# x issued on ScalarE's queue, SyncE's queue begins with the weights, and the tanh table loaded behind the denominators

## The chip, the cores and the metric

The kernel runs on the 8 cores of one Trainium2 chip, one batch element of 128 tokens by 256 features on each core; no core talks to another. The time is that of the slowest core, in microseconds (us) on the device. The engines of a core are TensorE (PE, with PEld for its weight loads), VectorE (DVE), ScalarE (ACT), GpSimd (POOL) and SyncE (SP); SyncE and ScalarE each have a DMA queue of their own, and both queues are worked off by the same 16 DMA engines of the core.

## What is computed

A decoder layer in fp32: layernorm, attention of 16 heads whose projection weights come as fp4-like codes with a scale for each block of 32 rows; a second layernorm and a WKV recurrence with decay (exponentials, running sums over the tokens, a division); a third layernorm and 8 experts (one shared, 7 gated, the 3 best by a softmax gate) with silu.

```
x = x + attn(layernorm(x))          # q, k, v = ln @ (codes * scales) + b; softmax(q k / sqrt(128)) v @ wo + bo
x = x + wkv(layernorm(x), ctx)      # y = (e1*aa + e2*v) / (e1*bb + e2), over 128 tokens
x = x + moe(layernorm(x))           # silu(x @ w1) * (x @ wg) @ w2, weighted by the gate
```

## The kernel before, in words

The program of each engine is written out by hand, and semaphores order them. The work has three parts.

Attention goes over 4 groups of 4 heads. Each group has four tiles of weights (Q, K, V, O) of 128 x 1024 numbers, 512 KB, that come through `w_st` in the order of `LOADS`, and are multiplied in place by their scales. For the first tiles the scales are spread over the partitions by TensorE: a table `sc_raw` of 64 x 512 is split on ScalarE and VectorE into a high part (L443) and a low part (L542) in `sc`, small matmuls with a 0/1 matrix (`spread`, L901 and L815) put the scales into PSUM banks, and VectorE multiplies (`scale_heads`, L553, for Q and K of group 0; `scale`, L562, for the next ones). Others go through shuffled rows and GpSimd.

x comes in one tile `first` of 128 x 322 numbers, 161 KB, which also holds the small constants (biases, decay, gate weights). Behind it VectorE takes the statistics (L523, L526, L529), GpSimd the reciprocal root (`rstd`, L307), VectorE the normalised `lnx` (L533), and then, in this order on VectorE, the low scale halves (L542), the multiplies L553 for Q, L553 for K, L562 for V, and the key copy `kT` (L596). TensorE begins with `keep_warm(12)`, 12 matmuls on a cleared tile that show as 24 records (L888), then the two transposes of `lnx` (L802), the four small matmuls L901, and the projections (L831).

SyncE issues x, then the weights in the order of `LOADS`, with the 4 small loads of `shuf_rows` behind the third; from the 19th weight load on it waits for a free place. ScalarE issues the scale table, loads the function table with exp and ln, and waits for the scales.

The second part is the WKV recurrence: exponentials on ScalarE, running sums on VectorE, denominators as exp(-ln(.)) on ScalarE (`den_ps`, L480, and `dinv`, L483), `y` on VectorE (L708), and x3 with its transposed, centred form from TensorE (L979, L983). ScalarE copies the transposed x3 (`x3T`, L486; `x3f`, L488).

The third part is the experts. Their order on each engine is a string of steps (`EXPERTS_TENSOR` "U0 U1 U2 T0 U3 D0 T1 ...": U up-projection, T transposes of h, D down-projection). ScalarE's tanh of expert e (`tanh(e)`, L496) waits for its up-projection, the first one also for `half_r` (L717); VectorE forms `h` (L761, L763) and, between experts 0 and 1, the gate. The tanh needs another function table than ln: it is loaded behind `x3f` (L489).

Of the kernel before, what the change touches and what calls it, by code (L numbers as in the profile page):

```python
# [84 lines left out]
def load_of(g, m):  # L85

    return LOADS.index((g, m))
# [10 lines left out]
def decoder_layer(nc, x_in, scales_in, rows, shuf_in, ctx_in, weights, out):  # L98
    with ExitStack() as stack:
        def sb(name, shape, dt=F32):  # L100
            return stack.enter_context(nc.sbuf_tensor(name, shape, dt))
# [4 lines left out]
        def sem(name):  # L106
            return stack.enter_context(nc.semaphore(name))


        def tiles(t):  # L110
            return t.rearrange("p (k c) -> p k c", k=KT)

        first = sb("first", [P, D + C_ALL])
# [73 lines left out]
        x_ld, scales_ld, row_ld, shuf_ld, ctx_ld, rows_clear = (sem(n) for n in (  # L187
            "x_ld", "scales_ld", "row_ld", "shuf_ld", "ctx_ld", "rows_clear"))
# [38 lines left out]
        def stage(i):  # L227

            return w_st[i % STAGE]
# [39 lines left out]

        @block.sync  # L270
        def _(sp):
            sp.dma_start(first[:], x_in).then_inc(x_ld, 16)
            for i in range(FFN + NFFN):

                last = i - STAGE
                if last >= 0:
                    g, m = LOADS[last]
                    if m == Q:
                        sp.wait_ge(q_psum, g + 1)
                    elif m == K:  # L280
                        sp.wait_ge(k_psum, g + 1)
                    elif m == V:
                        sp.wait_ge(v_psum, g + 1)
                    elif m == O:
                        sp.wait_ge(wo_psum, g + 1)
                    else:
                        sp.wait_ge(pool_mul, POOLED.index((g, m - OVER)) + 1)
                sp.dma_start(stage(i)[:], weights[i]).then_inc(w_ld[i % STAGE], 16)
                if i == load_of(0, V):
                    sp.wait_ge(rows_clear, 1)  # L290
                    for b in range(P // BLK):
                        sp.dma_start(shuf_rows[b * BLK:b * BLK + 2 * len(SHUFFLES)], shuf_in[b]).then_inc(shuf_ld, 16)
                elif i == load_of(1, O):
                    sp.dma_start(row[:], rows).then_inc(row_ld, 16)
                elif i == FFN - 1:
                    sp.dma_start(ctx[:], ctx_in).then_inc(ctx_ld, 16)
            sp.wait_ge(out_s, 1)
            sp.dma_start(out, x[:]).then_inc(stored, 16)
            sp.wait_ge(stored, 16)
# [99 lines left out]
        def _(act):  # L399
# [32 lines left out]
            def copy_pT(n):  # L432
                some, _, t, _ = turn(n)
                act.wait_ge(t_psum, n + 1)
                need(act, o_psum, min(n, NG - 1))
                act.copy(pT[:, some], t).then_inc(pT_done, 1)  # L436


            act.dma_start(sc_raw[:], scales_in).then_inc(scales_ld, 16)
            act.preload_act_table_set("natural_log_exp_and_others")  # L440
            act.wait_ge(scales_ld, 16)
# [39 lines left out]
            for ct in range(KT):  # L481
                act.wait_ge(log_s, ct + 1)
                act.activation(dinv[:, ct], den_ps[ct], ACT.Exp, scale=-1.0).then_inc(inv_s, 1)  # L483
            for kt in range(KT):
                act.wait_ge(x3T_psum, kt + 1)
                act.copy(x3T[0][:, kt], x3T_ps[kt]).then_inc(x3_hi, 1)  # L486
            act.wait_ge(x3_lo, KT)
            act.copy(x3f, x3T_both).then_inc(x3_cp, 1)  # L488
            act.preload_act_table_set("exp_and_others")  # L489

            def tanh(e):
                act.wait_ge(up_psum, e + 1)
# [25 lines left out]
        def _(dve):  # L518
# [102 lines left out]
            def outputs(n):  # L621

                some, g, _, o = turn(n)
                dve.wait_ge(o_psum, n + 1)
                need(dve, wo_psum, g - 1)
                at = C_BV + GH * g
                bias = spread_over(cst[:, at + some.start:at + some.stop], S)
                dve.tensor_tensor(oT[g % 2][:, some], o, bias, add).then_inc(o_done, 1)
# [152 lines left out]
        def _(pe):  # L781
# [84 lines left out]
            def attend(n):  # L866
                some, g, _, o = turn(n)
                pe.wait_ge(pT_done, n + 1)
                pe.wait_ge(v_done, g + 1)
                for i in range(some.start, some.stop):  # L870
                    mm = pe.matmul(o[:, i - some.start], v_sb[g % 2][:, i], pT[:, i], start=True, stop=True)  # L871
                mm.then_inc(o_psum, 1)
# [224 lines left out]
```

## Time and profile before

| | us |
|---|---|
| median of 3 runs | 80.3 (80.09 to 80.69) |
| the profiled execution | 80.6 |
| its span, core 6, the slowest | 78.7 |
| spans of the 8 cores | 77.5 to 78.7 |
| TensorE busy on core 6 | 72.4 (92%) |
| VectorE, ScalarE, GpSimd busy | 52.5, 37.5, 55.3 |
| mean from HBM over the span | 218 GB/s |

The granted TensorE clock is 1.000 on all cores. The span runs from the first to the last instruction of a core; the time of the execution has some microseconds around it. Times in the rows below are from the span's start.

### The profile page before, as it was taken

The page shows a single profiled execution, that of the slowest core. Times are in us where ns is not written, and L with a number is a line of the kernel's source. Part 1 is how long each engine was busy: PE and PEld are TensorE (multiplying, and loading weights), DVE is VectorE, ACT ScalarE, POOL GpSimd, SP SyncE. Part 2 cuts the span into 40 slices and gives each one's busy share as a digit, 9 for nine tenths or more (in the row PEclk, how much of TensorE's full clock was granted, in tenths as well). Part 3 has the DMA queues.
Part 4 walks back from the last instruction along what each step waited for, and adds up shares of the span by engine and source line. Part 5 has one row for each costly group of instructions (what it writes and reads, how often), then busy time and mean ns, then how long its engine had stood idle before and what let it go on. Part 6 is the DMA issues. An engine that isn't in the chain of part 4 may idle for free.

```text
span 78.7 us, 1387 instructions; the slowest of 8 cores (77.5 to 78.7 us)
## 1 busy us (share of the span) xinstructions
PE 72.4 (92%) x452; PEld 61.4 (78%) x452; DVE 52.5 (67%) x129; ACT 37.5 (48%) x102; POOL 55.3 (70%) x55
## 2 busy tenths in 40 slices
PE   4998919999999999999999989998999999999960
PEld 4996819778895999869996768987888768888950
DVE  0865057999938979699927972684649894067720
ACT  3423140049318342370229595763499989152500
POOL 6129920009999899996199979979994999995000
PEclk9999999999999999999999999999999999999999
DMA  0968989999999999999999999999300000000001
GB/s 14 320 98 269 315 283 367 329 298 352 331 335 337 368 294 356 341 345 276 352 339 385 314 339 302 296 331 296 121 8 0 0 0 0 0 0 0 0 0 67
DMA packets 5238, 17.27 MB, mean 219 GB/s; under 512 B 632, under 2 KB 1016, under 8 KB 5232
## 3 DMA queue, kind: packets, MB, share of 16 engines
q1 hardware_dynamic: 5152, 17.07, 67.3%
q10 hardware_dynamic: 80, 0.13, 0.5%
q8 instruction: 3, 0.05, 0.2%
q14 instruction: 3, 0.02, 0.1%
HBM read 17.06 MB, written 0.13 MB: 218 GB/s over the span
## 4 chain that ended last, share of the span: by engine, by line
PE 69%; DVE 12%; DMA 12%; issue 2%; SPq 1%; ACT 1%; DVEq 0%
DMA w_st<-weights 12%; PE k_ps L831 10%; PE ws_ps L881 7%; PE bc_ps L795 7%; PE q_ps L831 5%; PE ws_ps L1031 4%; PE v_ps L843 4%; PE t_ps L871 4%; PE k_ps L795 4%; PE ws_ps L795 4%; PE q_ps L795 4%; DVE first L682 3%; PE ws_ps L854 3%; DVE w_st L562 3%; PE bc_ps L888 2%
## 5 line engine op out<-in xcount | busy, mean ns | idle before, releaser
L328 POOL TENSOR_TENSOR w_st<-w_st,shuf 128x512 f32<-128x512 f32 x12 | 15.0, 1275 | 10.2 <-DMA w_st<-weights 7.8
L423 ACT ACTIVATE ws_ps<-ws_ps,nmx 128x128 f32<-128x128 f32 x14 | 4.7, 338 | 10.6 <-DVE nmx L602 10.6
L831 PE MATMUL k_ps<-xnf,w_st 128*128 128x128 f32 x64 | 8.0, 278 | 1.7 <-DVE w_st L553 1.6
L831 PEld LDWEIGHTS q_ps<-xnf,w_st 128*128 128x128 f32 x64 | 7.7, 192 | 2.0 <-issue 2.0
L831 PEld LDWEIGHTS k_ps<-xnf,w_st 128*128 128x128 f32 x64 | 7.5, 192 | 2.3 <-issue 2.0
L570 DVE STREAM_SHUFFLE shuf<-shuf_rows 128x512 f32<-128x512 f32 x12 | 8.6, 732 | 0.0
L831 PE MATMUL q_ps<-xnf,w_st 128*128 128x128 f32 x64 | 7.9, 276 | 0.2 <-DVE w_st L553 0.2
L881 PE MATMUL ws_ps<-w_st,oT 128*128 128x256 f32 x32 | 7.9, 380 | 0.0
L843 PE MATMUL v_ps<-w_st,xnf 128*128 128x512 f32 x16 | 7.7, 593 | 0.0
L335 POOL TENSOR_TENSOR w_st<-w_st 128x1024 f32<-128x1024 f32 x3 | 7.1, 2358 | 0.1
L888 PE MATMUL bc_ps<-y 128*128 128x128 f32 x36 | 6.0, 340 | 1.1 <-DVE y L630 1.1
L888 PEld LDWEIGHTS bc_ps<-y 128*128 128x128 f32 x36 | 5.8, 253 | 1.2 <-DVE y L630 1.1
L881 PEld LDWEIGHTS ws_ps<-w_st,oT 128*128 128x128 f32 x32 | 5.7, 190 | 1.0 <-issue 0.5
L313 POOL TENSOR_TENSOR w_s1l<-w_st,w_s1h 128x1024 fp32r<-128x1024 f32 x2 | 4.8, 2382 | 0.5 <-ACT w_s1h L404 0.5
L313 POOL TENSOR_TENSOR w_s0l<-w_st,w_s0h 128x1024 fp32r<-128x1024 f32 x2 | 4.7, 2366 | 0.0
L436 ACT COPY pT<-t_ps 128x512 f32<-128x512 f32 x3 | 1.8, 585 | 5.8 <-PE t_ps L863 5.8
L854 PEld LDWEIGHTS ws_ps<-kT,qT 128*128 128x128 f32 x28 | 3.7, 191 | 0.9 <-issue 0.8
L414 ACT ACTIVATE qT<-q_ps,bq 128x128 f32<-128x128 f32 x12 | 3.5, 380 | 1.9 <-PE q_ps L831 1.9
L1031 PE MATMUL ws_ps<-w_st,oT 128*128 128x256 f32 x16 | 4.2, 384 | 0.0
L843 PEld LDWEIGHTS v_ps<-w_st,xnf 128*128 128x128 f32 x16 | 2.7, 191 | 1.5 <-issue 1.4
L854 PE MATMUL ws_ps<-kT,qT 128*128 128x128 f32 x28 | 3.8, 277 | 0.0
L871 PE MATMUL t_ps<-pT,v 128*128 128x128 f32 x28 | 3.8, 275 | 0.0
(257 smaller groups left out, 177.2 us busy)
## 6 DMA issues: line engine op xcount, KB each, us to landing
w_st<-weights SPq DMA_DIRECT2D x31, 512.0 KB, 17.4
row<-rows SPq DMA_DIRECT2D x1, 263.0 KB, 20.0
first<-x_in SPq DMA_DIRECT2D x1, 161.0 KB, 2.3
sc_raw<-scales_in ACTq DMA_DIRECT2D x1, 128.0 KB, 2.9
ctx<-ctx_in SPq DMA_DIRECT2D x1, 128.0 KB, 17.4
out<-first SPq DMA_DIRECT2D x1, 128.0 KB, 1.7
shuf_rows<-shuf_in SPq DMA_DIRECT2D x4, 28.0 KB
```

Source lines behind the costliest of these rows:

```text
L313: p = pool.tensor_tensor(lo[:, at], whole(i)[:, at], hi[:, at].bitcast(F32), ALU.subtract)
L328: p = pool.tensor_tensor(half, half, by, ALU.mult)
L335: pool.tensor_tensor(stage(c)[:], stage(c)[:], stage(by)[:], ALU.mult).then_inc(pool_mul, 1)
L570: dve.stream_shuffle(shuf[n % SHUFS][:, k * HALF:(k + 1) * HALF], shuf_rows[:], [2 * n + k] * BLK).then_inc(shuffled, 1)
L795: mm = pe.matmul(out_, l[a], r[b], start=start and n == i == 0, stop=stop and n == len(passes) - 1 and i == len(pairs) - 1)
L831: mm = pe.matmul(ps[:, i * S:(i + 1) * S], w[:, at:at + DH], xnf[:, kt], start=kt == 0, stop=kt == KT - 1)
L843: mm = pe.matmul(v_ps[:], xnf[:, kt], w[:, kt * HALF:(kt + 1) * HALF], start=kt == 0, stop=kt == KT - 1)
L854: mm = pe.matmul(scores_at(g, i), qT[:, i], kT[:, i], start=True, stop=True)
L871: mm = pe.matmul(o[:, i - some.start], v_sb[g % 2][:, i], pT[:, i], start=True, stop=True)
L881: mm = pe.matmul(w_ps[:, 0:D], oT[g % 2][:, i], w[:, at[i]:at[i] + D], start=g == i == 0, stop=g == NG - 1 and i == GH - 1)
L888: pe.matmul(bc_ps[1][:, 0:P], y[:, 0], y[:, 0], start=True, stop=True)
L1031: mm = pe.matmul(w_ps[:, 0:D], hT[e % HS][:, kt], w[:, at:at + D], start=e == kt == 0, stop=False)
```

## The change

The load of x leaves SyncE's program and becomes the first instruction of ScalarE's, ahead of the load of the scale table. SyncE's first instruction is then the first weight load. Apart from that, the load of the table that holds tanh moves from behind the copy of `x3f` to behind the denominators, ahead of the copies of `x3T`. Nothing else changes; line numbers between the first and the second place are one lower.

```
@@ -269,7 +269,6 @@
         @block.sync
         def _(sp):
-            sp.dma_start(first[:], x_in).then_inc(x_ld, 16)
             for i in range(FFN + NFFN):
@@ -436,6 +435,7 @@
                 act.copy(pT[:, some], t).then_inc(pT_done, 1)
+            act.dma_start(first[:], x_in).then_inc(x_ld, 16)
             act.dma_start(sc_raw[:], scales_in).then_inc(scales_ld, 16)
             act.preload_act_table_set("natural_log_exp_and_others")
             act.wait_ge(scales_ld, 16)
@@ -481,12 +481,12 @@
             for ct in range(KT):
                 act.wait_ge(log_s, ct + 1)
                 act.activation(dinv[:, ct], den_ps[ct], ACT.Exp, scale=-1.0).then_inc(inv_s, 1)
+            act.preload_act_table_set("exp_and_others")
             for kt in range(KT):
                 act.wait_ge(x3T_psum, kt + 1)
                 act.copy(x3T[0][:, kt], x3T_ps[kt]).then_inc(x3_hi, 1)
             act.wait_ge(x3_lo, KT)
             act.copy(x3f, x3T_both).then_inc(x3_cp, 1)
-            act.preload_act_table_set("exp_and_others")
```

SyncE at the start of the program, before (`first` is x, `w_st` the weight tiles):

```order
L272 DMA first<-x_in 128x322
L288 DMA w_st<-weights 128x1024 x3
L292 DMA shuf_rows<-shuf_in 14x512 x4
L288 DMA w_st<-weights 128x1024 x12
L294 DMA row<-rows 128x526
```

and with the change:

```order
L287 DMA w_st<-weights 128x1024 x3
L291 DMA shuf_rows<-shuf_in 14x512 x4
L287 DMA w_st<-weights 128x1024 x12
L293 DMA row<-rows 128x526
L287 DMA w_st<-weights 128x1024 x4
```

Every weight load stands one place further ahead. ScalarE at the start of the program, with the change (before, the row of `first` is missing and all others are the same):

```order
L438 DMA first<-x_in 128x322
L439 DMA sc_raw<-scales_in 64x512
L440 ACT_TABLE_LOAD
L443 CAST sc<-sc_raw 64x256 x2
L446 COPY xnf<-k_ps 128x256
```

The table load and the casts stand behind one more DMA issue. ScalarE between the denominators and the first tanh, as a difference (`dinv` are the denominators, `x3Th` the high part of the transposed x3, `pT` the tile under `x3f`):

```order
 L483 ACTIVATE dinv<-t_ps 128x128
 L483 ACTIVATE dinv<-k_ps 128x128
-L486 CAST x3Th<-bc_ps 128x128 x2
-L488 COPY pT<-bc_ps 128x256
-L489 ACT_TABLE_LOAD
+L484 ACT_TABLE_LOAD
+L487 CAST x3Th<-bc_ps 128x128 x2
+L489 COPY pT<-bc_ps 128x256
 L496 ACTIVATE th<-q_ps,half_r 128x256
```

The table load has moved past the three copies of x3, and the tanh stands directly behind the last of them.

## Rows read from the trace of the kernel before

**Rows 1.** Spans and granted TensorE clock of the cores, three of the eight.
```profile
core 0: 78.0 us, clock 1.000
...
core 6: 78.7 us, clock 1.000
core 7: 77.9 us, clock 1.000
```
**Rows 2.** Chain of waits, core 6: start us, length us, what.
```profile
1.69 9.08 DMA w_st<-weights
...
13.76 0.06 DVE kT L596
...
63.31 0.44 PE ws_ps L802 x2
...
65.16 0.22 PE v_ps L802 x2
```
**Rows 3.** Timeline, core 6, start: start us, length us, engine, line, operation, [idle before].
```profile
0.80 0.55 ACTq L439 DMA_DIRECT2D sc_raw<-scales_in  x1
...
0.80 0.37 SPq L272 DMA_DIRECT2D first<-x_in  x1
...
1.22 1.37 SPq L288 DMA_DIRECT2D w_st<-weights  x3
...
3.17 0.43 DVE L523 BATCH_NORM_STATS2 st<-first 128x6 f32<-128x256 f32 x1 [0.24 <-DMA first<-x_in]
...
3.76 0.71 ACT L443 CAST sc<-sc_raw 64x256 fp32r<-64x256 f32 x2 [1.10 <-DMA sc_raw<-scales_in]
...
5.12 0.75 DVE L542 TENSOR_TENSOR sc<-sc_raw,sc 64x256 fp32r<-64x256 f32 x2
...
5.69 0.75 PE L901 MATMUL bc_ps<-sc,spread 128*128 128x256 f32 x4
```
**Rows 4.** Timeline, core 7, VectorE, statistics of x and first multiply.
```profile
4.01 0.43 DVE L523 BATCH_NORM_STATS2 st<-first 128x6 f32<-128x256 f32 x1 [1.09 <-DMA first<-x_in]
...
7.39 1.28 DVE L553 TENSOR_TENSOR w_st<-w_st,bc_ps 128x512 f32<-128x512 f32 x2 [0.67 <-PE bc_ps L901]
```
**Rows 5.** Timeline, core 0, warm-up of TensorE and the same places of VectorE.
```profile
1.12 5.49 PE L888 MATMUL bc_ps<-y 128*128 128x128 f32 x24 [1.12 <-DVE y L630]
...
3.44 0.43 DVE L523 BATCH_NORM_STATS2 st<-first 128x6 f32<-128x256 f32 x1 [0.52 <-DMA first<-x_in]
...
7.75 1.28 DVE L553 TENSOR_TENSOR w_st<-w_st,bc_ps 128x512 f32<-128x512 f32 x2 [1.60 <-PE bc_ps L901]
...
12.96 0.69 DVE L596 TENSOR_TENSOR kT<-k_ps,first 128x512 f32<-128x512 f32 x1 [1.36 <-PE k_ps L831]
```
**Rows 6.** DMA by queue, core 6, 2.5 to 3.0 us (q10 ScalarE's, q1 SyncE's).
```profile
DMA packets 102, 0.18 MB, mean 368 GB/s; under 512 B 23, under 2 KB 34, under 8 KB 102
...
q10 hardware_dynamic: 68, 0.11, 58.9%
q1 hardware_dynamic: 34, 0.08, 57.7%
```
**Rows 7.** Windows, core 6: busy per engine, then clock, DMA share, GB/s.
```profile
4.00:4.50 0.50, 0.50 (x5) 0.50 (x4) 0.00 (x0) 0.47 (x2) 0.42 (x1) 1.00 0.70 66
```
**Rows 8.** Timeline, core 6, from the denominators to the first tanh.
```profile
53.81 0.29 ACT L483 ACTIVATE dinv<-k_ps 128x128 f32<-128x128 f32 x1
...
55.40 0.49 ACT L486 CAST x3Th<-bc_ps 128x128 fp32r<-128x128 f32 x2 [1.31 <-PE bc_ps L979]
...
57.12 1.28 ACT L489 ACT_TABLE_LOAD   x1
...
57.73 0.15 DVE L717 TENSOR_SCALAR half_r<-rstd 128x1 f32<-128x1 f32 x1 [0.42 <-POOL rstd L307]
...
58.42 0.47 ACT L496 ACTIVATE th<-q_ps,half_r 128x256 f32<-128x256 f32 x1
```
**Rows 9.** Waits from 53 to 79 us, core 6: us, times, longest.
```profile
PEld ws_ps L802 <- DVE h L763: 0.4, 1, 0.4
```

More of the change, by code:

```diff
@@ L271, in _ @@
         def _(sp):
-            sp.dma_start(first[:], x_in).then_inc(x_ld, 16)
             for i in range(FFN + NFFN):
@@ L436, in copy_pT @@
                 act.copy(pT[:, some], t).then_inc(pT_done, 1)
+            act.dma_start(first[:], x_in).then_inc(x_ld, 16)
             act.dma_start(sc_raw[:], scales_in).then_inc(scales_ld, 16)
@@ L483, in _ @@
                 act.activation(dinv[:, ct], den_ps[ct], ACT.Exp, scale=-1.0).then_inc(inv_s, 1)
+            act.preload_act_table_set("exp_and_others")
             for kt in range(KT):
@@ L488, in _ @@
             act.copy(x3f, x3T_both).then_inc(x3_cp, 1)
-            act.preload_act_table_set("exp_and_others")
             def tanh(e):
```

## The prediction

> **What bounds the kernel now.** Start with the spans of all cores: they run from 77.5 to 78.7 us, the slowest is core 6, and the time of that execution was 80.6 us, so 1.9 us lie around the span [rows 1]. The median of the runs shown is 80.3 us, so this execution is 0.3 us slow against it; I sum against its own parts and give the result as a time of a typical run, 80.3 us where nothing changes.
>
> Then the chain of waits of core 6 [rows 2]. It is a wait for weights until 10.8 us (the second 512 KB load, the keys' weights, issued at 1.69 us), then vector work and TensorE, and from 14 us on almost only TensorE. The key copy `kT` stands at 13.76 us and the span ends 64.94 us later; on core 0 the same distance is 78.0 - 12.96 = 65.04 us [rows 1, 5]. So each core's time is "when does `kT` of group 0 start" plus 65 us, and everything that the first edit can do is done before that point.
>
> The timelines of the first microseconds show three things that compete for that point. First x: on core 7 it is there at 4.01 us, and the first multiply of the query weights (L553) starts at 7.39 us, 3.38 us later, through batch statistics, the scale halves and TensorE [rows 4]. Second the warm-up matmuls: on core 0 x is there at 3.44 us, which would allow L553 at 6.82 us, but the 24 warm-up records run from 1.12 us for 5.49 us, and L553 starts only at 7.75 us [rows 5]. So x has 0.93 us of slack on core 0 and about none on core 7. Third the weights: core 6 is the one that waits for them [rows 2]. From L553 to `kT` it is 12.96 - 7.75 = 5.21 us on core 0 [rows 5].
>
> **Part one: x moves to ScalarE's queue.** SyncE loses one issue. The three weight issues after it take 1.37 us, 0.46 us each, so every weight issue comes 0.42 us earlier (1.22 to 0.80 us) [rows 3]. ScalarE gains one issue ahead of the scale table. Its one issue took 0.55 us, against 0.37 us on SyncE [rows 3]. The table load behind it and the two scale casts move by about that much. The first cast starts at 3.76 us, its sums are taken by VectorE from 5.12 us on, so half a microsecond there is covered by the statistics of x [rows 3]. If the scales come late beyond that cover, the chain from the cast to the end of the four small matmuls L901 is: half the casts 0.36 us, then 1.32 us from the start of L542 (5.12) to the end of L901 (5.69 + 0.75), 1.7 us in all, so the scales may land 3.38 - 1.7 = 1.7 us behind x before they count [rows 3].
>
> What counts is when x lands. Before, SyncE's queue brings x first and weights only behind it; the only rival of x is the scale table (128 KB). Afterwards 512 KB of weights stand at the head of SyncE's queue at the same instant as the 161 KB of x on ScalarE's. The trace has one stretch with both queues at work: from 2.5 to 3.0 us the queue q10 (ScalarE's) moved 68 packets and q1 34 [rows 6]. So both queues get turns in the same half microsecond; neither waits for the other to be empty. And the order of start counts: x and the scale table were both issued at 0.80 us, and the table, though the smaller, was there 0.59 us after x (3.76 against 3.17 us) [rows 3].
>
> The price of that, from both sides. Below: x is served as if alone, cost 0. Likely: each of the 16 engines takes one packet from each queue in turn; x has 8 rows of each engine's share, and so has the first weight tile, so 161 + 512 = 673 KB pass until x is complete, against 161 + 128 = 289 KB before. The difference, 384 KB, takes 1.04 us at the 368 GB/s of that stretch, and I take 1.2 us since that is the fastest stretch of the start [rows 6]. Above: from 4.0 to 4.5 us core 6 moves only 66 GB/s [rows 7]; if the end of x falls into that hole, or x is queued wholly behind the weights, it costs another 0.6 to 1.2 us, and I take 2.4 us as the end. I take 1.2 us, because rows 6 show turns and not an empty queue.
>
> The Trainium skill bears on this. Its page "DMA: Bandwidth & Descriptors", section "Queues, rings and completion order", says that each DMA engine goes round the queues it has work for, a packet from each, and its section "Issuing engines are not separate DMA queues" that a second issuing engine saves only the time of issuing. The trace agrees as far as it goes, with the 68 and 34 packets side by side; by that rule the edit buys 0.42 us of issue and pays the 384 KB.
>
> With 1.2 us: core 7 ends at 77.9 + 1.2 = 79.1 us; core 0 pays 1.2 - 0.93 = 0.27 and ends at 78.3; core 6 has x at 3.17 + 1.2 = 4.37 us, L553 at 7.75, `kT` at 12.96, still ahead of the 13.76 us that its weights allow, so it stays at 78.7 us [rows 1 to 5]. The weights themselves gain little: what moves ahead of the second load is the same in bytes (x, scales, first load), and the queue is never short of it.
>
> **Part two: the tanh table.** The load takes 1.28 us, and the first tanh follows it at 58.42 us with nothing between [rows 8]. What tanh needs beyond the table, `half_r`, is there at 57.73 + 0.15 = 57.88 us, so tanh gains about 0.5 us [rows 8]. In its new place the load begins where the last denominator ends, 53.81 + 0.29 = 54.10 us, and ends at 55.40 us with its 0.02 us of start; there ScalarE was idle for 1.31 us until 55.40 us, waiting for TensorE [rows 8]. So the cover is exactly as long as the load: the cast L486 may move by 0.02 us, and if the cover were gone all of the 1.28 us would stand before the first expert's matmuls.
>
> Who uses the earlier tanh? TensorE is busy without a gap through the experts, with one place where it is short: the transposes of expert 1 take 0.44 us in the chain, and the same two of the next expert 0.22 us [rows 2]; TensorE's weight loads waited 0.4 us there for `h` of expert 1 [rows 9]. `h` of expert 1 stands behind the gate and expert 0 on VectorE, all of which waits for the first tanh, so it comes 0.5 us earlier and the 0.22 us go. I take 0.2 us as the gain; the bounds are 0 (the excess has another cause) and 0.3 us. The rest of the earlier tanh is wasted on an engine that waits for TensorE anyway.
>
> **Sum.** Slowest core 79.1 - 0.2 = 78.9 us, plus 1.9 us: 80.8 us. In a typical run, where no core waits for its weights as long as core 6, the cores like 7 set the time and the sum is the same, 0.5 us over the median.
>
> **The rivals.**
> One: x isn't hurt (a few small packets slip between the large ones, as the 68 against 34 may also be read [rows 6]), and the weights come 0.42 us earlier. Then core 6 ends at 78.3 and core 0, held by the warm-up, at 78.0; less 0.2 that is 78.1 + 1.9 = 80.0 us, and down to 79.7 us in a typical run. For it: core 6 is bound by weights. Against: bytes, not issue, seem to pace the weights, and x, on the slower to start of the two queues, would have to land as early as before. This is the case on the other side, decided by whether x lands less than 0.5 us later. Chance 0.27.
> Two: x lands 2 to 3 us later, since it falls into the hole at 4 us or stands behind the first weights, and the scales behind it. Core 7: 77.9 + 2.4 - 0.2 + 1.9 = 82.0 us. For it: the 0.59 us by which ScalarE's queue trailed. Chance 0.18.
> Three: the moved table load takes longer than its cover, because ScalarE must first run empty. Then x3 and the first expert come later by the excess; with one more load time, 1.28 us, 80.8 + 1.1 = 81.9 us. Against it: today from the end of the copy ahead of it to the tanh behind it there is only the load, 57.12 to 58.42 us [rows 8]. The skill's page "ScalarE: Activation LUTs", section "What ACT_TABLE_LOAD costs", puts a drain of about 1.38 us on top of 1.283 us; this trace has the 1.28 us and no drain. Chance 0.03.
> The forecast itself, x 0.6 to 1.9 us late with the small gain at the tanh, has 0.50, its own range 80.2 to 81.5 us; 0.02 is left for the rest.
>
> **How the numbers follow.** The predicted time is the forecast's, 80.8 us. The range goes from 79.7 us (rival one) to 82.0 us (upper price of x). A run of three rounds can tell about 1% from no change, 0.8 us. Faster than 79.5 us needs more than rival one gives: 0.06. Slower than 81.1 us: rivals two and three, and somewhat under a third of the forecast's own case: 0.36. Same: 0.58.
>
> **What would show it.** In the profile after: the time at which the batch statistics (L523) start, per core; right if 4.3 to 5.3 us, rival one if under 4.3. L553 then starts 3.4 us behind it, and `kT` 5.2 us behind that. The scale cast should start within 1.7 us of x. The table load should sit from 54.1 to 55.4 us (shifted with the start) with the cast L486 right behind it, and the transposes of expert 1 at 0.22 us in the chain. I am wrong if x lands as before, if weights land earlier by the 0.42 us, or if the warm-up hides the delay on all cores.

## The result and the profile after

| | before | changed |
|---|---|---|
| median, us | 80.5 (80.09 to 81.08, 4 runs) | 86.66 (85.9 to 87.12, 4 runs) |
| ratio | | 1.0758 [1.0703, 1.0814] |
| profiled execution, us | 80.6 | 87.12 |
| span of the slowest core, us | 78.7 | 84.9 |

The change costs 7.6%, 6.2 us. The forecast was 80.8 us, with 82.0 us as its upper end. Medians here are over all executions, while ratios and their intervals leave out those in which some cores ran disturbed and longer, and every profiled execution is an undisturbed one but that of `e10` (84.0 us), of which only the start is read. The spans of the cores, with their granted TensorE clock, against [rows 1]:

```profile
core 0: 82.9 us, clock 0.976
...
core 6: 84.9 us, clock 0.940
core 7: 82.1 us, clock 0.978
```

Over the eight cores the spans are 4.2 to 6.3 us longer, and the mean granted clock is below one on all of them. Both come from the start. The timeline of core 6 over its first 21 us, against [rows 3]:

```profile
0.80 1.32 SPq L287 DMA_DIRECT2D w_st<-weights  x3
0.81 0.39 ACTq L438 DMA_DIRECT2D first<-x_in  x1
...
1.12 4.29 PE L888 MATMUL bc_ps<-y 128*128 128x128 f32 x24 [1.12 <-DVE y L630]
1.23 0.52 ACTq L439 DMA_DIRECT2D sc_raw<-scales_in  x1
...
7.32 0.43 DVE L523 BATCH_NORM_STATS2 st<-first 128x6 f32<-128x256 f32 x1 [4.38 <-DMA first<-x_in]
...
9.39 0.66 PE L802 MATMUL k_ps<-ident,lnx 128*128 128x128 f32 x2 [3.98 <-DVE lnx L533]
10.76 0.71 ACT L443 CAST sc<-sc_raw 64x256 fp32r<-64x256 f32 x2 [7.70 <-DMA sc_raw<-scales_in]
...
11.76 1.19 PE L901 MATMUL bc_ps<-sc,spread 128*128 128x256 f32 x4 [1.71 <-DVE sc L542]
...
13.07 1.29 DVE L553 TENSOR_TENSOR w_st<-w_st,bc_ps 128x512 f32<-128x512 f32 x2 [1.12 <-PE bc_ps L901]
...
14.46 3.46 PE L831 MATMUL q_ps<-xnf,w_st 128*128 128x128 f32 x16
...
20.27 0.69 DVE L596 TENSOR_TENSOR kT<-k_ps,first 128x512 f32<-128x512 f32 x1 [3.52 <-PE k_ps L831]
```

Read it in this order. x was there at 3.17 us and is now there at 7.32 us. The scale table was there at 3.76 us and is now there at 10.76 us. The warm-up matmuls (L888) end at 5.41 us, so TensorE stands still for 3.98 us, does two transposes, and stands still again. The query matmuls L831, 16 of them, then take 3.46 us; in the kernel before, on the same core, they took 2.02 us:

```profile
7.55 2.02 PE L831 MATMUL q_ps<-xnf,w_st 128*128 128x128 f32 x16 [0.21 <-DVE w_st L553]
```

The four small matmuls L901 take 1.19 us where they took 0.75 us. Five of the cores, and the mean over all eight (L553 is the multiply of the query weights, the first of its kind):

| core | x, before | x, after | scales, before | scales, after | L553, after | kT, before | kT, after |
|---|---|---|---|---|---|---|---|
| 0 | 3.44 | 7.19 | 3.88 | 10.12 | 12.43 | 12.96 | 18.28 |
| 3 | 3.37 | 5.57 | 3.82 | 8.94 | 11.25 | 12.51 | 18.51 |
| 4 | 3.76 | 5.43 | 4.06 | 10.21 | 12.52 | 12.98 | 19.48 |
| 6 | 3.17 | 7.32 | 3.76 | 10.76 | 13.07 | 13.76 | 20.27 |
| 7 | 4.01 | 5.59 | 4.50 | 9.10 | 11.27 | 12.61 | 17.44 |
| mean of 8 | 3.62 | 6.52 | 4.12 | 10.04 | 12.33 | 12.87 | 18.92 |

L553 starts 2.31 us behind the scales on seven cores and 2.17 us on the eighth, while its distance to x runs from 5.2 to 7.1 us. So it is the scale table, which the prediction had covered, that releases the query weights. The chain of waits of core 6 says the same, against [rows 2], where it hung on a weight load:

```profile
1.23 9.51 DMA sc_raw<-scales_in
10.76 0.41 ACT sc L443
...
68.88 0.86 PE ws_ps L1031 x4
69.74 0.22 PE ws_ps L802 x2
```

Its last line belongs to part two: the transposes of expert 1, 0.44 us before, take 0.22 us. From `kT` to the end of the span it is 84.9 - 20.27 = 64.6 us, against 64.9 us before.

The windows of core 6 (busy per engine, then clock, DMA share, GB/s) show the clock:

```profile
5.00:10.00 5.00, 1.02 (x6) 0.50 (x4) 1.18 (x4) 0.00 (x0) 0.56 (x1) 0.74 0.96 271
10.00:15.00 5.00, 3.29 (x12) 2.88 (x12) 2.69 (x6) 1.42 (x6) 2.81 (x8) 0.50 1.02 317
15.00:20.00 5.00, 5.00 (x34) 4.92 (x33) 1.75 (x3) 1.22 (x5) 1.43 (x3) 0.74 0.99 325
```

TensorE was busy for 1.02 of the 5 us from 5 to 10 us, and from 10 to 15 us it was granted 0.50, which is 1.2 GHz. Before, the clock was 1.00 throughout. It isn't the wait for x alone that does this: on cores 3, 4 and 7, where x was there by 5.6 us, the two transposes L802 still took 0.41 us (0.66 us at the lower clock on core 6), and only after the wait for the scales did the query matmuls take 3.51, 3.21 and 2.42 us.

### The profile page after: what moved, and what is told of

Its sections match the earlier page's. It is cut to its first block, busy times and chain, and to the rows that moved or that the text cites. A ratio compares the mean times of both kernels' runs of the same rounds, so it can differ in the third digit from the quotient of the medians.

```text
span 84.9 us, 1387 instructions; the slowest of 8 cores (82.1 to 84.9 us)
## 1 busy us (share of the span) xinstructions
PE 74.6 (88%) x452; PEld 64.0 (75%) x452; DVE 52.3 (62%) x129; ACT 37.4 (44%) x102; POOL 55.4 (65%) x55
## 4 chain that ended last, share of the span: by engine, by line
PE 71%; DMA 11%; DVE 11%; issue 2%; ACT 1%; ACTq 0%; DVEq 0%
DMA sc_raw<-scales_in 11%; PE k_ps L831 9%; PE q_ps L831 8%; PE ws_ps L881 7%; PE bc_ps L795 7%; PE ws_ps L1031 4%; PE v_ps L843 4%; PE t_ps L871 4%; PE k_ps L795 3%; PE ws_ps L795 3%; PE q_ps L795 3%; DVE first L682 3%; PE ws_ps L854 3%; DVE w_st L562 3%; PE bc_ps L888 2%
## 5 line engine op out<-in xcount | busy, mean ns | idle before, releaser
L327 POOL TENSOR_TENSOR w_st<-w_st,shuf 128x512 f32<-128x512 f32 x12 | 15.1, 1277 | 10.6 <-DVE shuf L570 10.5
L831 PEld LDWEIGHTS q_ps<-xnf,w_st 128*128 128x128 f32 x64 | 9.4, 226 | 1.6 <-issue 1.4
L422 ACT ACTIVATE ws_ps<-ws_ps,nmx 128x128 f32<-128x128 f32 x14 | 4.8, 339 | 10.3 <-DVE nmx L602 8.8
L831 PE MATMUL q_ps<-xnf,w_st 128*128 128x128 f32 x64 | 9.3, 308 | 0.0
L831 PE MATMUL k_ps<-xnf,w_st 128*128 128x128 f32 x64 | 7.9, 277 | 0.2 <-DVE w_st L562 0.2
L831 PEld LDWEIGHTS k_ps<-xnf,w_st 128*128 128x128 f32 x64 | 7.5, 192 | 0.5 <-DVE w_st L562 0.4
L888 PE MATMUL bc_ps<-y 128*128 128x128 f32 x36 | 5.8, 330 | 1.1 <-DVE y L630 1.1
L888 PEld LDWEIGHTS bc_ps<-y 128*128 128x128 f32 x36 | 5.6, 243 | 1.2 <-DVE y L630 1.1
L596 DVE TENSOR_TENSOR kT<-k_ps,first 128x512 f32<-128x512 f32 x4 | 2.8, 688 | 4.0 <-PE k_ps L831 4.0
L306 POOL TENSOR_TENSOR rstd<-veps,mhalf 128x1 f32<-128x1 f32 x2 | 1.1, 568 | 6.1 <-DVE veps L529 6.0
L802 PE MATMUL k_ps<-ident,lnx 128*128 128x128 f32 x2 | 0.7, 434 | 4.0 <-DVE lnx L533 4.0
```

The lines of the kernel that those rows point to most:

```text
L327: p = pool.tensor_tensor(half, half, by, ALU.mult)
L422: a = act.activation(at, at, ACT.Exp, bias=nmx[:, i:i + 1], accum_out=rsum[:, i:i + 1])
L831: mm = pe.matmul(ps[:, i * S:(i + 1) * S], w[:, at:at + DH], xnf[:, kt], start=kt == 0, stop=kt == KT - 1)
L888: pe.matmul(bc_ps[1][:, 0:P], y[:, 0], y[:, 0], start=True, stop=True)
```

## The experiments

The theory after the result: x and the scales are both late because two small loads on ScalarE's queue share the DMA engines with a 512 KB load that was issued on the other queue at the same instant, and the lower clock is what follows from TensorE's idle time. The rivals were that ScalarE's queue is slow whatever stands beside it, that the moved table load has a part in the loss, that the size of the weights' packets decides, and that x alone, or the scales alone, carry it. Runs of `e1` to `e4` shared one set of runs of the kernel before (81.0 us), those of `e5` and `e7` to `e9` another (80.75 us), and the last three a third (81.32 us).

**One part at a time.** `e1` has the queue change alone, `e2` the table alone.

`e1` against the change:

```
                 act.activation(dinv[:, ct], den_ps[ct], ACT.Exp, scale=-1.0).then_inc(inv_s, 1)
-            act.preload_act_table_set("exp_and_others")
...
             act.copy(x3f, x3T_both).then_inc(x3_cp, 1)
+            act.preload_act_table_set("exp_and_others")
```

`e2` against the kernel before:

```
                 act.activation(dinv[:, ct], den_ps[ct], ACT.Exp, scale=-1.0).then_inc(inv_s, 1)
+            act.preload_act_table_set("exp_and_others")
...
             act.copy(x3f, x3T_both).then_inc(x3_cp, 1)
-            act.preload_act_table_set("exp_and_others")
```

> Only x on ScalarE's queue; the tanh table stays where it was. Theory (the queue change alone costs the 6 us, the table move gives 0.3 us back): 86.9 us, first key copy to end of span 65 us again, x landing at 5.6 to 7.3 us and the scales at 9 to 11 us. Rival (the table move has a part in the loss): 80.5 to 85 us.

> Only the tanh table moved; x on SyncE's queue as before. Theory: 0.3 to 0.4 us faster, 80.1 to 80.2 us, with the transposes of expert 1 at 0.22 us in the chain and the table load ending within 0.02 us of the cast behind it. Rival (what came back between the key copy and the end is the other start's doing): 80.5 us, no change.

`e1` took 87.23 us, 1.0765 [1.0682, 1.0849]: the whole loss. `e2` took 80.73 us, against 81.0 us for its own runs of the kernel before: 0.9947 [0.990, 0.9994], a gain of half a per cent that its interval just separates from nothing, and the best ratio of all versions. Where it comes from is read in the two chains of waits, first of `e1` (core 0), then of `e2` (core 7), at the first two experts:

```profile
69.26 0.93 PE ws_ps L1031 x4
70.19 0.02 issue
70.21 0.44 PE ws_ps L802 x2
```
```profile
62.94 0.86 PE ws_ps L1031 x4
63.80 0.22 PE ws_ps L802 x2
```

From 1.39 to 1.08 us, so 0.31 us; the kernel before has 1.40 us there on core 6. ScalarE's timeline of `e2`, core 7, shows the load in its cover:

```profile
54.40 0.28 ACT L483 ACTIVATE dinv<-k_ps 128x128 f32<-128x128 f32 x1
54.70 1.28 ACT L484 ACT_TABLE_LOAD   x1
56.00 0.49 ACT L487 CAST x3Th<-bc_ps 128x128 fp32r<-128x128 f32 x2
...
58.58 0.47 ACT L496 ACTIVATE th<-q_ps,half_r 128x256 f32<-128x256 f32 x1 [0.88 <-DVE half_r L717]
```

The load takes 1.28 us and the cast stands 0.02 us behind it. The tanh now waits for `half_r` and no longer for the table. The Trainium skill's page "ScalarE: Activation LUTs", section "What ACT_TABLE_LOAD costs", adds a drain of about 1.38 us to each change of set; here there is none to see, on either side of the load, so the measurement decides against it for this place.

**Which queue is beside which load.** `e3` keeps the change but lets SyncE wait for x before its first weight load. `e7` keeps x on ScalarE's queue and puts the scales at the head of SyncE's. `e8` puts both on SyncE's queue, x first, with the table moved.

`e3` against the change:

```
         def _(sp):
+            sp.wait_ge(x_ld, 16)
             for i in range(FFN + NFFN):
```

`e7` against the change (in `e8` the line stands behind the load of x, which is back in SyncE's program):

```
         def _(sp):
+            sp.dma_start(sc_raw[:], scales_in).then_inc(scales_ld, 16)
             for i in range(FFN + NFFN):
...
-            act.dma_start(sc_raw[:], scales_in).then_inc(scales_ld, 16)
```

> As the change, but SyncE waits for x to have landed before its first weight load. Theory (x is late because its packets take turns with 4 KB weight packets): x lands at 3 to 3.5 us although it is on ScalarE's queue, the scales within 1 us of it; the weights then come 2.5 us later than before and set the time, about 82 to 83 us. Rival (ScalarE's queue itself is slow): x lands at 5.5 us or later also with nothing beside it.

> As the change, but the scale table leads SyncE's queue ahead of the weights, x stays on ScalarE's. Theory (what stands beside x in the other queue sets its landing): scales at 4 to 5 us, x at 5 to 6.5 us since only 4 of its 8 turns are shared with large packets, and with x 3.4 us ahead of the first multiply 82.5 to 84 us. Rival (x alone on ScalarE's queue lands as late as with the change): x at 5.4 to 7.6 us and 84 to 85 us.

> x, then the scale table, then the weights, all on SyncE's queue, and the tanh table behind the denominators. Theory (order in one queue keeps small loads ahead of the weights; weights are paced by bytes, not by their issue 0.4 us later): x at 3.2 to 3.8 us, scales at 3.7 to 4.4 us, 80.2 us, as with the moved table alone. Rival (two queues are needed to start both at once; the weights' issue counts): weights 0.4 us later, 80.9 us.

| | ratio | x there, us | scales there, us | kT, us |
|---|---|---|---|---|
| e3 | 1.0274 [1.0185, 1.0363] | 3.0 to 3.6 | 5.0 to 6.3 | 13.0 to 15.1 |
| e7 | 0.9999 [0.9958, 1.0041] | 3.3 to 4.0 | 3.7 to 4.6 | 12.7 to 14.3 |
| e8 | 1.0029 [0.9979, 1.0078] | 2.9 to 3.5 | 4.7 to 5.4 | 12.0 to 14.0 |

`e7` settles the first rival: x on ScalarE's queue lands as it did on SyncE's when the load that starts beside it is the 128 KB of scales. The queue isn't the cause. `e7` alone doesn't tell whether it is the company or the order: its first weight load is issued at 1.41 us, so x has 0.6 us of lead over the weights (`e10` below separates them). The expectation of `e7` missed, x at 5 to 6.5 us and 82.5 to 84 us: the weights that came 0.6 us behind x did not hold it. `e3` cures x, but its weights are issued from 3.0 us on, and the slowest core (3) waits for them. Its timeline, at the multiply of the key weights and at `kT`:

```profile
11.71 1.28 DVE L554 TENSOR_TENSOR w_st<-w_st,ws_ps 128x512 f32<-128x512 f32 x2 [2.52 <-DMA w_st<-weights]
...
15.07 0.68 DVE L597 TENSOR_TENSOR kT<-k_ps,first 128x512 f32<-128x512 f32 x1
```

So a cure must not cost the weights 2 us. The scales of `e3` came 1.7 to 3.1 us behind x and not within the 1 us expected (the last section comes back to that). In `e8` the scales are 0.8 us later in the mean than before, and L553 waits for its weights on seven cores and never starts less than 2.1 us behind the scales, so they don't hold it. `e7` and `e8` both have the moved table, whose gain alone is 0.5% (`e2`, 0.9947): against that they are 0.5 and 0.8% slower, with intervals that just overlap. Their weights are issued at 1.41 and 1.81 us and not at 1.22 us, which fits the rival that `e8` named (weights later, 80.9 us) better than its theory (80.2 us); no run isolates it.

**What a head start is worth.** `e10` lets SyncE wait for a memset of GpSimd that ends at 1.61 us, so that its weights are issued at 1.63 us and not at 0.80 us. No transfer is awaited.

```
         def _(sp):
+            sp.wait_ge(rows_clear, 1)
             for i in range(FFN + NFFN):
```

> The change, but SyncE waits for the clearing of shuf_rows on GpSimd (L340, 1.08 + 0.53 = 1.61 us on core 6 of the changed kernel) before its first weight load, so the weights are issued at about 1.65 us instead of 0.80, behind both small loads on ScalarE's queue (0.81 and 1.23). Theory (the small loads lose because the packets of a 512 KB load are already queued when theirs arrive; whoever is first is served first): x lands at 3.2 to 4 us, the scales, whose packets start some 0.6 us behind x's and so about level with the weights, at 4.5 to 6.5 us, and the time is 80.5 to 82.5 us. Rival (ScalarE's queue loses to SyncE's in any order of arrival, because the engines take turns between queues): x at 5 us or later, scales at 8 us or later, 84.5 to 86.7 us.

It took 82.1 us, 1.0101 [0.9986, 1.0217]. x is there at 3.15 to 3.99 us on all cores, as before. The scales are at 4.00 to 7.64 us, later than expected on three cores, and only there the query weights are late (9.1 to 10.0 us against 7.6 to 8.2 us on the other five). The packets that the two queues moved in the first 3.2 us of core 6, in the change, in `e10` and in `e7`:

```profile
q1 hardware_dynamic: 43, 0.18, 23.0%
q10 hardware_dynamic: 14, 0.02, 1.5%
```
```profile
q10 hardware_dynamic: 192, 0.25, 33.7%
q1 hardware_dynamic: 2, 0.01, 2.2%
```
```profile
q10 hardware_dynamic: 144, 0.16, 20.2%
q1 hardware_dynamic: 90, 0.17, 19.8%
```

The same two instructions on the same queue move 14 packets where a weight load was issued with them, and 192 where it came 0.8 us later. So x is held by the order of issue across the two queues and not by its queue or its company as such. The scales, with only 0.40 us of lead (1.23 against 1.63 us), are cured in part: 6.3 us in the mean, against 10.0 us in the change and 4.1 us before. A lead is also what the kernel before gave x, by the order of issue on SyncE's queue.

**Packets.** `e5` issues x as two DMAs of 161 of its 322 columns each; `e9` writes the first three weight loads as packets of 2 KB and not 4 KB.

`e5`, then `e9`, each against the change (in `e9` for the loads 0 to 2 alone, whose weights stand in memory in that order):

```
-            act.dma_start(first[:], x_in).then_inc(x_ld, 16)
+            act.dma_start(first[:, 0:161], x_in[:, 0:161]).then_inc(x_ld, 16)
+            act.dma_start(first[:, 161:322], x_in[:, 161:322]).then_inc(x_ld, 16)
...
+                    src = src.rearrange("(a q) (t c) -> (q t) a c", a=2, t=2)
+                    dst = dst.rearrange("p (a c) -> p a c", a=2)
```

> As the change, but x comes in two DMAs of 161 columns each on ScalarE's queue, so 256 packets of 644 B instead of 128 of 1288 B, the bytes unchanged. Theory (the DMA engines take one packet of each queue in turn, so the number of packets of x counts): x lands 2 to 3 us later than with the change, at 8 to 10 us, the scales at 11 to 13 us, and the time is 88 to 90 us. Rival (the queues share by bytes, or ScalarE's queue stands behind a fixed backlog): x at 5.5 to 8 us plus 0.4 us for the second issue, 87 us.

> As the change, but the first three weight loads are cut into 256 packets of 2 KB each instead of 128 of 4 KB (same bytes, same issues; the host lays these tiles out in two halves). Theory (one packet of each queue in turn): each turn now moves half as much beside x and the scales, x lands at 4 to 5.5 us, the scales at 6 to 8 us, and the time is 83 to 84.5 us. Rival (shares by bytes, or a fixed backlog): x at 5.4 to 7.6 us, scales at 9 to 11 us, 86.5 us.

`e5` took 87.51 us, 1.0888 [1.0783, 1.0994], under the 88 to 90 us expected, with x at 7.9 to 10.3 us as expected and the scales at 9.5 to 11.6 us, earlier than the 11 to 13 us. `e9` took 86.61 us, 1.0776 [1.0683, 1.087], with x at 5.0 to 7.5 us, about as in the change; its expectation missed. The DMA view of core 6 from 2.5 to 7.0 us, in the change, in `e5` and in `e9`:

```profile
DMA packets 369, 1.00 MB, mean 223 GB/s; under 512 B 33, under 2 KB 161, under 8 KB 369
...
q1 hardware_dynamic: 219, 0.83, 59.8%
q10 hardware_dynamic: 150, 0.18, 24.3%
```
```profile
q1 hardware_dynamic: 287, 1.06, 77.2%
q10 hardware_dynamic: 287, 0.18, 19.2%
```
```profile
DMA packets 538, 0.95 MB, mean 210 GB/s; under 512 B 29, under 2 KB 157, under 8 KB 538
...
q1 hardware_dynamic: 393, 0.78, 71.5%
q10 hardware_dynamic: 145, 0.17, 22.0%
```

In `e5` x has twice as many packets for the same bytes, and is later by 2.5 us in the mean (9.04 against 6.52 us). By the time x is there, SyncE's queue has moved 1.35 to 1.64 MB over the cores, against 0.87 to 0.97 MB in the change. So x's bytes alone don't set its delay; the number of its pieces does. Whether these are packets or DMAs isn't shown, as `e5` doubles both. But `e9` halves the weights' packets and wins next to nothing (6.19 us in the mean for x): 393 to 145 on core 6, 2.7 for one, with about as many bytes of weights in the stretch (0.78 against 0.83 MB; up to x's landing 0.55 to 0.88 MB over the cores). A rule "one packet for one" fails twice: it would have halved the weights' bytes beside x in `e9`, and in the change it would have let about as many weight packets pass as x has rows, 128, where SyncE's queue had moved 229 to 254 packets when x was there. What the turns are counted in stays open. The Trainium skill's page "DMA: Bandwidth & Descriptors", section "Queues, rings and completion order", has each engine go round the queues with a packet from each, and a packet hold some 9 to 17 descriptors; x has 8 rows on each of the 16 engines, so an estimate from that figure, with one descriptor for a row, would have x pass in one turn. This trace disagrees. What the profile counts as packets are single rows here, and on core 6 ScalarE's queue moved 34 of them from 2.5 to 3.5 us, 50 from 3.5 to 5 us and 66 from 5 to 7 us: x is spread over the whole stretch.

**x or the scales.** `e11` leaves x alone on ScalarE's queue and issues the scales on SyncE's behind the first weight load. `e6` has the two loads of ScalarE's queue in the other order.

`e11`, then `e6`, each against the change:

```
                 sp.dma_start(stage(i)[:], weights[i]).then_inc(w_ld[i % STAGE], 16)
+                if i == 0:
+                    sp.dma_start(sc_raw[:], scales_in).then_inc(scales_ld, 16)
...
-            act.dma_start(sc_raw[:], scales_in).then_inc(scales_ld, 16)
```
```
+            act.dma_start(sc_raw[:], scales_in).then_inc(scales_ld, 16)
             act.dma_start(first[:], x_in).then_inc(x_ld, 16)
-            act.dma_start(sc_raw[:], scales_in).then_inc(scales_ld, 16)
```

> The change, but the scales go out on SyncE's queue behind the first weight load; x stays alone on ScalarE's queue beside the weights. It splits the loss between the two loads. Theory (the scales decide the end of the Q chunk, by scales + 2.31 us, and x late by itself costs only what it exceeds them by): x at 5.4 to 7.6 us as in the change, scales at 6 to 8 us, the Q chunk (L553) no longer at scales + 2.31 us on every core but at about x + 3.4 us where x is the later, so at 9 to 11 us, and the time is 83 to 84.5 us. Rival (x alone carries the loss): scales early, yet the time stays at 86 to 87 us. Second rival (the scales alone carry it): x late, yet the time is 80.5 to 82 us.

> The change with the two loads of ScalarE's queue in the other order: scales, then x. Both stand beside the weight loads of SyncE's queue. Theory (a small load loses by its place behind others, the one issued later more): scales at 5 to 6.5 us, x at 8 to 10 us, the Q chunk (L553) at x + 3.4 us, 11.5 to 13.5 us, and the time is 86 to 88 us. Rival (the loss of the change is that of the scales, and scales in front cure it): x at 6 to 7.5 us, Q chunk at 9.5 to 11 us, 83 to 84.5 us.

`e11` took 84.8 us, 1.0492 [1.0416, 1.0568], just over the 83 to 84.5 us expected. Its timeline on core 6:

```profile
7.27 0.43 DVE L524 BATCH_NORM_STATS2 st<-first 128x6 f32<-128x256 f32 x1 [4.34 <-DMA first<-x_in]
7.67 0.71 ACT L444 CAST sc<-sc_raw 64x256 fp32r<-64x256 f32 x2 [5.15 <-DMA sc_raw<-scales_in]
...
11.10 1.29 DVE L554 TENSOR_TENSOR w_st<-w_st,bc_ps 128x512 f32<-128x512 f32 x2 [1.11 <-PE bc_ps L902]
```

The scales, now in the queue of the weights and behind one of them, are there 3.1 us earlier than on the same core of the change. x is as late as there, and the query weights follow x by 3.83 us (3.38 to 3.83 us over the cores; the longer one where the clock has fallen). Against the change this buys (1.0758 - 1.0492) x 80.5 = 2.1 us: the part of the scales. The rest, 4.9% or some 4 us, stays with x and what follows from it, so neither load alone carries the loss. `e6` took 89.63 us, 1.1077 [1.0999, 1.1156], worse than both expectations: scales at 6.0 to 8.3 us, x at 10.0 to 12.2 us. Whoever is second on that queue lands 3.1 to 5.1 us behind the first (2.9 to 4.8 us in the change), and x, with 3.83 us of work behind it against the 2.31 us of the scales, is the worse one to be second.

**The clock.** `e4` is the change with TensorE kept at work: 28 matmuls of warm-up for 12, and 8 more such matmuls behind the transposes of x.

```
-WARM_START, WARM_X2 = 12, 6
+WARM_START, WARM_X2 = 28, 6
...
             transposes(k_ps, lambda kt: lnx[:, kt * P:(kt + 1) * P]).then_inc(xnT_psum, 1)
+            keep_warm(8)
```

> As the change, but 16 more warm-up matmuls ahead of the transposes and 8 behind them, so that TensorE does not idle until the scales are there. Theory (part of the loss is TensorE at its lower clock from about 7 to 17 us): granted clock 1.00 on all cores, the scale matmuls and the first query projection at 2.0 us again instead of 3.25, key copy 1 to 2 us earlier, 85 us. Rival (the clock only fills a wait for data): time within 0.3 us of the change, 86.6 us.

It took 84.99 us, 1.0505 [1.0435, 1.0575]. The clock is 1.000 on all cores, the query matmuls take 2.02 us again, and `kT` stands at 17.7 to 17.8 us on six cores, although x (5.7 to 9.1 us) and the scales (9.1 to 11.3 us) are as late as in the change. So between 1.7 us (of the medians) and 2.0 us (of the ratios) comes back with the clock, net of what the longer warm-up itself costs: L553 starts at 12.77 us in the mean, 0.44 us later than in the change. The rows put the clock's part at two places. From L553 to `kT` every core of `e4` takes 5.2 us, where the change takes 6.59 us in the mean; and from the scales to L553 it is 1.86 us where nothing else holds L553 at full clock (three cores each of `e3` and `e10`, one of `e4`) and 2.31 us at the lower one. That is 1.38 + 0.45 = 1.8 us.

## Why the prediction was wrong

The loss, added up over the means of the eight cores: x alone, with 3.83 us behind it, would have put L553 at 6.52 + 3.83 = 10.35 us, 2.94 us later than the 7.41 us of before. The scales put it at 12.33 us, another 1.98 us. From L553 to `kT` it is 6.59 and not 5.46 us, another 1.13 us. The rest of the span is 0.53 us shorter. That is 5.5 us, as the mean span has it (83.55 against 78.03 us); the slowest core pays 6.2 us. The clock is in two of these terms: 0.45 us in the work ahead of L553, and 1.38 us behind it, against which 0.25 us of waiting for key weights is gone (5.46 against 5.21 us).

- **What bounds the kernel.** That each core ends 65 us after its `kT` held (64.6 to 64.7 us after), and everything was decided before that point. That core 6 is held by its weights held for the kernel before only.
- **The issues.** They held: weights at 0.80 us, 0.42 us earlier, to no use; x's issue on ScalarE took 0.39 us, and the scales' came 0.43 us later.
- **x at 1.2 us: the first failed step.** x came 1.6 to 4.2 us later, 2.9 us in the mean. Both factors of the estimate were off by about two. It took one weight row for each row of x, 673 KB until x is complete against 289 KB before. When x was there on core 6, the queues had moved 0.41 MB in the kernel before (by 3.17 us) and 1.13 MB with the change (by 7.32 us), 0.94 MB of it on SyncE's queue. So 0.72 MB more passed, not 0.384 MB. And I divided by 368 GB/s (rounding 1.04 us up to 1.2 us, "since that is the fastest stretch of the start"), where 0.72 MB in the 4.15 us by which x came later on core 6 is 173 GB/s. The half microsecond of [rows 6] ends just before x landed and shows small packets among small ones (102 packets for 0.18 MB, 1.8 KB each). It says what the scales suffer beside x's tail, not what x suffers behind weights: from 2.5 to 7.0 us of the change a packet was 2.7 KB in the mean, and the small queue got 150 turns in 4.5 us.
- **The scales: the failed step that weighs as much.** The prediction worked out that "the scales may land 1.7 us behind x before they count", and then never worked out when they would land. They landed 2.9 to 4.8 us behind x. Their 64 rows stand behind x's in the same queue, and the prediction put no price on that. The cover of 1.7 us was a little generous too: from the scales to L553 it is 1.86 us at full clock and 2.31 us at the lower one, not 1.7 us.
- **The clock: a term that was missing.** The warm-up was taken as something that holds the start back. When the input is 4 us late (core 6) it ends at 5.41 us, long before the real work, and the idle time behind it, for x or for the scales, costs 1.7 to 2.0 us on top of the delay.
- **The slack.** The 0.93 us of slack on core 0 was read rightly from the rows of before, and was too small to matter: x came 3.75 us later there.
- **Part two held.** Load in its cover, cast 0.02 us behind, tanh released by `half_r`, transposes 0.22 us; the gain is 0.31 us in the chain, where 0.2 us was taken and 0.3 us was the bound.
- **The rivals.** Two came nearest: its delay of x is what happened, 2.9 us in the mean, "and the scales behind it" included, but its 82.0 us priced x alone, and neither the scales nor the clock. One and three were wrong. That the kernel would be slower was forecast rightly, but by 0.5 us and through x alone.
- **The signs to look for.** x outside 4.3 to 5.3 us, L553 5.2 to 7.1 us behind it instead of 3.4, `kT` 5.9 to 7.3 us behind L553 instead of 5.2, the cast 2.9 to 4.8 us behind x instead of within 1.7: the signs name the failed steps, x's landing, the scales and the clock.

## What to carry to other kernels

A small load that the first work waits for is best issued ahead of the bulk loads; here 0.4 us of head start on the same queue, or 0.8 us across queues, was worth 3 us of x's landing time, while an issue slot saved on SyncE was worth nothing. When two small loads share a queue beside a bulk load, price the second one too, from its own packets, and check whose cover is shorter. And when an input comes later than the warm-up lasts, add what TensorE then does at 1.2 GHz, or lengthen the warm-up with the delay.

## What was not expected of the hardware

Splitting x into two DMAs of the same bytes made it land 2.5 us later beside the weights, and halving the weights' packets changed next to nothing; what decides a turn between the two queues is left open.

At 3.5 to 5 us the DMA engines slow down, in the change too (core 6: 179 GB/s, against 244 GB/s in the microsecond ahead of it and 246 GB/s in the two behind it). It doesn't need two queues in competition: in `e3`, core 3, the scales' queue had moved 185 of its packets by 3.0 us and 208 of 224 by 3.5 us, and then, from 3.5 to 5 us:

```profile
DMA packets 25, 0.10 MB, mean 64 GB/s; under 512 B 1, under 2 KB 1, under 8 KB 25
...
q1 hardware_dynamic: 23, 0.09, 55.8%
q10 hardware_dynamic: 2, 0.00, 0.4%
```

It looks like the hole of [rows 7] again. The low rate alone wouldn't show it, as the weights were issued only at 3.01 us there and move their first packets after 3.5 us; what shows it is that the last 16 packets of the scales' queue wait, with the other queue moving 23 in 1.5 us. It is why the scales of `e3` land only at 5.0 to 6.3 us; that it also holds those of `e10`, which land at up to 7.6 us, is likely but not shown. What opens the hole was not tried.
